# Rotations and output-weight splits moved from POOL to DVE in a three-layer transformer block

## The edit

Both calls of `rotate` move from POOL's program into DVE's, the key rotation after the key up-projection's last evacuation and the query rotation between the low parts of items 14 and 15. The low parts of items 18, 19 and 20 move from POOL to DVE, at three places between the steps of the head groups. The high part of item 19 moves from DVE to ACT, after the first group's `attn_hi`. The semaphores `hi_by_dve` and `lo_by_pool` go. The function `rotate` itself is as it was.

```diff
@@ -150,7 +150,7 @@
 
         raw_in = [sem(f"raw_in{i}") for i in range(RAW)]
-        hi_done, lo_done, hi_dve, lo_pool = sem("hi_done"), sem("lo_done"), sem("hi_by_dve"), sem("lo_by_pool")
+        hi_done, lo_done = sem("hi_done"), sem("lo_done")
         x_second, x_bias, bk_in, qrn_r, ropeq_step, f_lo13h = sem("x_second"), sem("x_bias"), sem("bk_in"), sem("qrn_ready"), sem("rope_q_step"), sem("f_lo13_half")
         x_in, wq_in, wo_in, small_in, mask_in = sem("x_in"), sem("wq_in"), sem("wo_in"), sem("small_in"), sem("mask_in")
         bq_in, bv_in, brope_in = sem("bq_in"), sem("bv_in"), sem("brope_in")
@@ -211,19 +211,8 @@
 
-        HI_DVE, LO_POOL = WOM_Q + 2, (WOM_Q + 1, WOM_Q + 2, WOM_Q + 3)
-
-        def hi_count(q):
-
-            return q + 1 - (q > HI_DVE)
-
         def split_at(q):
-
-            if q in LO_POOL:
-                return lo_pool, LO_POOL.index(q) + 1
-            return lo_done, q + 1 - sum(p < q for p in LO_POOL)
-
-
+            return lo_done, q + 1
 
         parts = []
         for c in range(2):
@@ -367,12 +356,6 @@
             gp.dma_start(brope[:, 0:1024], rows(a["bkr"])).then_inc(brope_in, 16)
             gp.dma_start(brope[:, 1024:2048], rows(a["bqr"])).then_inc(brope_in, 16)
             inverse_deviation(1)
-            gp.wait_ge(krn_r, 2)
-            gp.wait_ge(small_in, 64)
-            gp.wait_ge(s_mm, 2 * NPAIR)
-            rotate(nc.gpsimd, gp, krn, qd[:, 0:1024], ropek_step, 0, kr_roped)
-            gp.wait_ge(qrn_r, 2)
-            rotate(nc.gpsimd, gp, qrn, qd[:, 1024:2048], ropeq_step, 0, qr_roped)
             gp.wait_ge(qr_roped, 1)
             nc.gpsimd.memset(qd[DR:P, 1024:2048], 0.0).then_inc(qr_zero, 1)
             gp.wait_ge(qr_zero, 1)
@@ -380,20 +363,10 @@
             nc.gpsimd.memset(qrn[0:DR, :], 0.0).then_inc(qr_zero2, 1)
             gp.wait_ge(qr_zero2, 1)
 
-            def lo(q, made, count):
-                gp.wait_ge(made, count)
-                nc.gpsimd.tensor_tensor(where[q][1][:, :], raw[:, q % RAW, :], where[q][0][:, :], ALU.subtract).then_inc(lo_pool, 1)
-
-            lo(LO_POOL[0], hi_done, hi_count(LO_POOL[0]))
-            gp.wait_ge(lo_pool, 1)
             gp.wait_ge(ms_mm, 4)
             nc.gpsimd.memset(eraw2[2][96:P, 2 * D:3 * D], 0.0).then_inc(pad_ready, 1)
             gp.wait_ge(pad_ready, 3)
-            lo(LO_POOL[1], hi_dve, 1)
-            gp.wait_ge(lo_pool, 2)
-            lo(LO_POOL[2], hi_done, hi_count(LO_POOL[2]))
             gp.wait_ge(ma_mm, 4)
-            gp.wait_ge(lo_pool, 3)
             nc.gpsimd.memset(tri, 1.0).then_inc(tri_ready, 1)
             gp.wait_ge(tri_ready, 1)
 
@@ -555,6 +528,7 @@
             latent_pT(0)
             latent_exp(1)
             attn_hi(0)
+            hi(19)
             latent_exp(2)
             latent_pT(1)
             latent_exp(3)
@@ -630,7 +604,7 @@
             def lo(q):
                 w = stream[q][1]
                 dst = where[q]
-                v.wait_ge(hi_done, hi_count(q))
+                v.wait_ge(hi_done, q + 1)
                 nc.vector.tensor_tensor(dst[1][:, 0:w], raw[:, q % RAW, 0:w], dst[0][:, 0:w], ALU.subtract).then_inc(lo_done, 1)
 
             def v_evac(n):
@@ -857,7 +831,12 @@
             lo(13)
             up_evac(2, kT, 0)
             up_evac(3, kT, 0)
+            v.wait_ge(s_mm, 2 * NPAIR)
+            v.wait_ge(krn_r, 2)
+            rotate(nc.vector, v, krn, qd[:, 0:1024], ropek_step, 0, kr_roped)
             lo(14)
+            v.wait_ge(qrn_r, 2)
+            rotate(nc.vector, v, qrn, qd[:, 1024:2048], ropeq_step, 0, qr_roped)
             lo(15)
 
             v.wait_ge(bom_in, 16)
@@ -917,18 +896,18 @@
             up_evac(6, qT, 1)
             latent_mask(1)
             up_evac(7, qT, 1)
-            v.wait_ge(raw_in[HI_DVE % RAW], 16 * (HI_DVE // RAW + 1))
-            v.wait_ge(*freed[max(p for p in range(HI_DVE) if order[p] == order[HI_DVE])])
-            nc.vector.tensor_copy(where[HI_DVE][0][:, :], raw[:, HI_DVE % RAW, :]).then_inc(hi_dve, 1)
+            lo(18)
             latent_mask(2)
             latent_norm(1)
             attn_lo(0)
             latent_mask(3)
             latent_norm(2)
+            lo(19)
             latent_norm(3)
             attn_hi(1)
             attn_lo(1)
             attn_lo(2)
+            lo(20)
             attn_hi(3)
             attn_lo(3)
             lo13(0, 0)
```

## The program it belongs to

```python
def _layernorm(x, axis=-1, eps=1e-05): ...

def _L0_xattn_ref(x, cond, ...):           # 128 rows of x against 1024 keys, 16 heads
    q = _w8a8_linear(x, wq, bq); k = cond @ wk.T + bk; v = cond @ wv.T + bv
    attn = softmax(q k^T / sqrt(32) + mask)
    return _w8a8_linear(attn @ v, wo, bo)

def _L0_attn_ref(x, Wkd, bkd, Wqd, bqd, Wku, bku, Wvu, bvu, Wqu, bqu, Wkr, bkr, Wqr, bqr, Wo, bo):
    kv_c = x @ Wkd.T + bkd                                     # 128 wide
    q_c = x @ Wqd.T + bqd                                      # 384 wide
    k_cnt = (kv_c @ Wku.T + bku).reshape(b, s, 16, 128)
    v = (kv_c @ Wvu.T + bvu).reshape(b, s, 16, 128)
    q_cnt = (q_c @ Wqu.T + bqu).reshape(b, s, 16, 128)
    k_r = (x @ Wkr.T + bkr).reshape(b, s, 16, 64)
    q_r = (q_c @ Wqr.T + bqr).reshape(b, s, 16, 64)
    # _rope(t) = t * cos + concat(-t2, t1) * sin
    q_full = concat([q_cnt, _rope(q_r)]); k_full = concat([k_cnt, _rope(k_r)])
    scores = where(causal, q_full k_full^T / sqrt(192), -1e9)
    return (softmax(scores) @ v) @ Wo.T + bo

def _L0_ffn_ref(x, ...):                    # one shared and 16 routed experts, top 4
    scores = sigmoid(x @ gate_w.T) + gate_b ; weights = top 4, normalised
    return shared(x) + sum_e weights_e * silu((x @ w1_e) * (x @ w3_e)) @ w2_e

x = x + _L0_xattn_ref(_layernorm(x), ctx_2048, mask, ...)      # x is 2 x 64 x 512
x = x + _L0_attn_ref(_layernorm(x), ...)
x = x + _L0_ffn_ref(_layernorm(x), ...)
```

## Where the time went without the edit

| what | before |
|---|---|
| median of 3 runs | 382.54 us (381.36 to 383.13) |
| profiled execution, time / span | 381.26 us / 379.4 us |
| PE busy | 353.6 us (93%) |
| DVE busy | 265.8 us (70%) |
| ACT busy | 191.3 us (50%) |
| POOL busy | 53.1 us (14%) |
| chain that ended last | PE 74%, DVE 12%, POOL 7% |

### Profiler output for the unedited kernel

How to read it: one execution, slowest core, us unless ns; L and a number is a source line. 1 busy time by engine, 2 the same in 40 slices (tenths; PEclk the granted TensorE clock), 3 DMA queues, 4 the chain that set the end, 5 groups by cost and what they waited for, 6 DMA issues and landing times.

```text
span 379.4 us, 5095 instructions
## 1 busy us (share of the span) xinstructions
PE 353.6 (93%) x1970; PEld 300.0 (79%) x1972; DVE 265.8 (70%) x378; ACT 191.3 (50%) x263; POOL 53.1 (14%) x46
## 2 busy tenths in 40 slices
PE   5999999999999999999999297889989999999995
PEld 5878777777788877788887286768879999999994
DVE  3898739322222258687389819956899999999993
ACT  4522405222222346650277255556757878787861
POOL 1300000000000100002059924542000000000000
PEclk9899999999999999999999979899999999999999
DMA  7995202000000303237645626616469999999300
GB/s 213 409 340 193 104 29 79 34 2 0 2 0 2 84 0 109 86 116 266 182 146 187 236 97 242 257 70 229 155 240 351 367 350 354 355 351 345 109 0 29
DMA packets 17770, 63.72 MB, mean 168 GB/s; under 512 B 2353, under 2 KB 2481, under 8 KB 15825
## 3 DMA queue, kind: packets, MB, share of 16 engines
q1 hardware_dynamic: 17056, 61.02, 45.0%
q0 software_dynamic: 688, 2.36, 2.3%
HBM read 63.11 MB, written 0.26 MB: 167 GB/s over the span
## 4 chain that ended last, share of the span: by engine, by line
PE 74%; DVE 12%; POOL 7%; issue 2%; ACT 2%; DMA 1%; POOLq 0%; SPq 0%; DVEq 0%
PE proj L1017 9%; PE proj L1019 9%; PE proj L1018 9%; PE sps L1135 7%; PE pvp L1157 7%; PE pvp L1389 6%; PE tps L1145 4%; PE sps L1017 3%; PE sps L1019 3%; PE sps L1018 3%; PE pvp L1393 3%; POOL area L322 2%; POOL qd L317 2%; POOL qd L315 2%; DMA raw<-in_ctx 1%
## 5 line engine op out<-in xcount | busy, mean ns | idle before, releaser
L412 ACT ACTIVATE hl<-raw 128x2048 fp32r<-128x2048 f32 (+3 forms) x38 | 53.9, 1418 | 27.5 <-PE proj L1019 19.3
L1017 PE MATMUL proj<-hl 128*128 128x512 f32 x128 | 55.0, 430 | 2.7 <-DVE hl L705 2.5
L412 ACT ACTIVATE hl<-area 128x1408 fp32r<-128x1408 f32 (+1 forms) x39 | 54.0, 1414 | 4.4 <-PE tps L1019 4.4
L1019 PE MATMUL proj<-hl 128*128 128x512 f32 x128 | 50.7, 396 | 0.0
L1018 PE MATMUL proj<-hl 128*128 128x512 f32 x128 | 50.6, 395 | 0.0
L459 ACT ACTIVATE area<-area,nmax 128x1024 f32<-128x1024 f32 x16 | 18.4, 1151 | 61.7 <-DVE nmax L755 61.7
L906 DVE TENSOR_TENSOR hl<-area,hl 128x1408 fp32r<-128x1408 f32 x26 | 42.1, 1618 | 2.8 <-ACT hl L412 2.7
L634 DVE TENSOR_TENSOR hl<-raw,hl 128x2048 fp32r<-128x2048 f32 (+1 forms) x16 | 39.2, 2454 | 1.8 <-ACT hl L412 1.8
L752 DVE CUSTOM_DVE_ANT_0 area<-sps,mask 128x1024 f32<-128x1024 f32 x16 | 19.6, 1223 | 24.2 <-PE sps L1135 23.9
L1017 PEld LDWEIGHTS proj<-hl 128*128 128x128 f32 x128 | 24.5, 191 | 9.8 <-DVE hl L705 2.7
L1157 PEld LDWEIGHTS pvp<-area 128*128 128x128 f32 x256 | 30.4, 192 | 2.1 <-ACT area L412 0.6
(11 more groups left out here) (238 smaller groups left out, 706.1 us busy)
## 6 DMA issues: line engine op xcount, KB each, us to landing
area<-in_w1r SPq DMA_DIRECT2D x12, 704.0 KB, 6.5
area<-in_w3r SPq DMA_DIRECT2D x12, 704.0 KB, 7.8
area<-in_w2r SPq DMA_DIRECT2D x12, 512.0 KB, 4.2
raw<-in_wom SPq DMA_DIRECT2D x4, 1024.0 KB, 4.8
raw<-in_ctx SPq DMA_DIRECT2D x3, 1024.0 KB, 11.5
raw<-in_wqu SPq DMA_DIRECT2D x4, 768.0 KB, 4.4
raw<-in_w1r SPq DMA_DIRECT2D x4, 704.0 KB, 6.4
raw<-in_w3r SPq DMA_DIRECT2D x4, 704.0 KB, 7.6
```

Of the source, the lines that this page charges most:

```text
L412: return nc.scalar.activation(o, i, ACT.Copy)
L1017: nc.tensor.matmul(o, w[0], m[0], start=start, stop=False)
L1019: return nc.tensor.matmul(o, w[0], m[1], start=False, stop=stop)
```

## Measured

The edit saved 3.3% of the run time.

| what | after |
|---|---|
| median of 4 runs | 369.79 us (369.35 to 370.22) |
| before, 4 runs | 381.95 us (380.84 to 383.13) |
| ratio after / before | 0.9672, 95% interval 0.9643 to 0.9700 |
| profiled execution, time / span | 370.22 us / 368.4 us |
| PE / DVE / ACT / POOL busy | 351.8 / 263.8 / 193.1 / 15.8 us |

What follows compares the result with a forecast made beforehand. Where the change acts, TensorE was taken to wait for POOL and later for DVE. The terms 6.5 + 7.95 - 4.5 = 9.95 us, about 10, took 382.5 to 372.6 us, range 369.5 to 376.5.

Steps and rivals of the forecast that it cites:

- The rotation's step: Ahead of the latent attention: rotations on DVE take about 3.8 us each, so the first latent scores start about 6.5 us earlier.
- The hold-up's step: In the latent attention: two DVE operations on 128x4 elements, held up by POOL's subtractions, give back 4.0 + 3.95 = 7.95 us.
- the price of DVE's added splits: Three splits of 2.28 us on DVE less the 1.2 us cast, 5.6 us net; about 4.5 us delays the output projections.
- The passage to the end: At the expert stage, TensorE and DVE both nearly full: an earlier start passes to the end, about 10 us.
- The opposite case: Long small DVE operations aren't POOL's doing and stay; DVE carries 13.2 us more against the 7.6 us wait: 388 us; slower 0.02.

## Looking back

### Why the time fell by 12 us where 10 were forecast

The kernel went from about 382 us to 369.79 us (ratio 0.9672, 0.9643 to 0.9700). The forecast was 372.6 us: the median lies just inside the lower edge of the stated range of 369.5 to 376.5 (two of the four runs, 369.45 and 369.35, lie below it), and the gain of 12.2 to 12.5 us is about a quarter larger than the 9.95 us of the sum. That sum had three terms: 6.5 us for the rotations, 7.95 us for hold-ups of DVE, less 4.5 us for the work that DVE takes over. Measured, they are 7.0 + 8.3 - 2.9 = 12.4 us: the largest miss is the last term, by 1.6 us.

**The main cause.** POOL's float32 work from SBUF to SBUF was bad twice. With the rotations alone moved to DVE the kernel took 374.72 us against 382.36 (7.6 us less): TensorE had stood 7.6 us for POOL's last addition, and a rotation that took POOL 12 to 13 us takes DVE 3.8. By an estimate from the rows about 6.9 us of those 12 to 13 were POOL's own work and the rest POOL standing behind DVE's splits. With the three splits alone moved it took 376.93 us (5.4 us less): two DVE operations on 128x4 elements, held up for 4.17 and 4.12 us until POOL's subtraction had ended, fell to 0.17 us. The two ratios multiply to 0.9688. (By the ratios and not the medians the two halves are 7.2 and 4.8 us.)

**The rotation's step was right in its mechanism and in its walk.** I had walked the orders forward and put the end of the key rotation at 207.8 us and of the query rotation at 213.3 us. They ended at 208.39 and 213.77 us in a trace whose stage begins 0.63 us later, so at 207.8 and 213.1. The first latent scores began at 218.15 in place of 224.50 us: 6.35 + 0.63 = 7.0 us earlier in the stage, where I had 6.5. That the move of slow work onto the busier DVE pays is no paradox: DVE's other splits there fell from 3.52 to 1.75 us, since POOL no longer stood in their way.

**The hold-up's step was right.** I had read the two long small operations as DVE waiting for POOL's subtraction, worth 7.95 us. With POOL's three subtractions shortened from 2048 to 8 columns, and nothing else changed, both fell to 0.17 us and the kernel took 374.04 us, 8.3 us less; the 0.35 us above my 7.95 are within the noise. With POOL given unused subtractions in the changed kernel, on data that nobody waits for, the small operations grew again to 2.40 and 0.86 us and the time to 373.65 us. The Trainium skill has the rule on the page "SBUF — State Buffer", section "SBUF: two separate sides": the side that comes second "fully blocks". The trace agrees: POOL's subtraction began at 231.85 us and ended at 236.36, the long operation began at 232.22 and ended at 236.39.

**The step that failed is the price of DVE's added splits.** I took 5.6 us of net work and let 4.5 us of it reach the end. It cost 2.9 us: 376.93 us with the splits on DVE against 374.04 us with POOL's subtractions cut short and none on DVE; the trace has 2.8 us at the addition that ends the stage. The split of item 18 in place of the cast cost about its difference, 1.2 us. That of item 19 added only 0.7 us more, though it lasts 2.28: most of the rest fell into 0.91 us in which DVE had waited for ACT's last exponential and 0.42 us for a TensorE product. That of item 20 put the fourth group's last operation 3.5 us behind (250.82 against 247.32 us), and 2.8 us of that reached the addition, 0.9 us more than without it. I had named such waits but given them 1.1 us in all; they took 2.7.

**The clock was missing from the sum, a second and smaller fault.** TensorE's granted share was 0.84 from 215 to 237 us and 0.79 from 237 to 245 us in the kernel before; of its two levels, 2.4 and 1.2 GHz, the lower one was granted for a part of each. From 217 to 223 us the share was 0.50, which begins within the 7.65 us in which TensorE stood; from 237 to 239 us it was 0.50 again, right after TensorE had stood 2.69 us for a DVE operation behind the first hold-up. The transposes behind the first stand took 1.97 us and the next matmuls 0.63 us each, against 1.09 and 0.40 us in the changed kernel, whose granted share is 1.00 in every stage. The kernel before with 33 unused matmuls put into that wait took 378.32 us, 4.1 us less in the medians and 3.3 us by the ratio; 1.8 us of it stood at the first latent scores, and 1.56 us was the second hold-up, shorter because POOL's split now began further ahead of it. The Trainium skill, page "TensorE: Matmul & The Clock Gate", section "What's actually happening", says that "the default state is throttled, and activity releases the throttle", and these runs agree. This gain isn't to be added to the others: it is one of the ways in which the removed waits paid. Between the end of the query rotation and the first scores the forecast left 218.0 - 213.3 = 4.7 us, where the kernel before had 5.45 and the changed one 4.32 us; so most of what full-rate matmuls gave there was in the 6.5 us, put down to the splits and not to the clock. Within the terms as measured the clock can account for no more than the 0.5 and 0.35 us by which the first two came out larger.

**The passage to the end was right.** The last operation ahead of the experts began 11.05 us earlier and the span is 11.0 us shorter. The opposite case, 388 us because the long small operations were DVE's own, is refuted by the kernel with the cut subtractions.

What stays open: how much of POOL's 25.0 us for both rotations was POOL's own pace and how much DVE in its way is only estimated. Its first two products ended 1.16 us after a DVE split, its two additions 2.27 and 2.19 us after one, and one product of 128x1024 took 2.38 us with no split before it; that makes about 6.9 us for a rotation and 13.8 us of the 25.0. Rotations on POOL with a silent DVE weren't tried, so whether another order of DVE's splits would have saved part of the wait without the move isn't known.

### What to carry to other kernels

When a tiny DVE operation, of 0.17 us elsewhere, ends with a POOL operation that began before it, moving POOL's SBUF work to DVE can be cheaper than its duration says: count the DVE time that comes back along with the time that goes in. A duration of POOL's read beside DVE's splits contains waiting in the same way, as the additions here did (3.8 us, of which only the last 2.3 us lie behind the split's end). Price added work on an in-order engine against each wait that it already has behind the place, not by one factor for all. And a wait of TensorE costs more than its length when the clock falls in it, as in the 7.65 us here; put the slower matmuls behind it into the sum.

### What the runs showed that I had not expected

Which operations POOL holds up differs sharply. During its third split in the kernel before, from 251.90 to 256.50 us, DVE operations that read one operand from PSUM kept their pace:

```profile
252.82 1.13 DVE L899 SCALAR_TENSOR_TENSOR hl<-proj,hbias,hl 128x128 fp32r<-128x128 f32 x4 [2.44 <-ACT hl L549]
254.42 0.69 DVE L890 TENSOR_TENSOR hl<-proj,hbias 128x512 fp32r<-128x512 f32 x1 [0.48 <-PE proj L1320]
```

They take 1.12 and 0.68 us with POOL still. So the third split held nothing up, and of the DVE operations that met POOL's arithmetic, those with all operands in SBUF were held when POOL had begun first: the tensor-scalar on 128x4 elements (0.17 to 4.17 us), the splits (1.75 to 3.52 us). A split that had begun 0.16 us ahead of POOL, at 193.85 us, kept its 2.28 us. POOL's memsets, which read nothing, stood apart: in the changed kernel one ran inside DVE's split at 241.84 us and kept its 0.32 us, while the operation behind it, which reads SBUF, took 1.61 us in place of 0.52.

An unused float32 matmul of 128x128 stands as two records and took 0.226 us at full clock (14.01 us for 62). The trace of before has 24 such records in 2.94 us, 0.12 us each, and I had taken a record for a matmul.
